# Cross products of fields in seven even passes, without a separate rest pass

## The chip, the cores and the metric

One core of a Trainium2 chip runs the kernel. The metric is the device time of one execution in microseconds (us), the median over the runs; less is better.

## The reference

For each of 512 samples, 39 fields are looked up in 39 tables (16 floats each), so `e` is 512 x 39 x 16. Two layers of products follow, and a small network:

```python
# _cin(e, [W0, W1]); X0 = e, Xi = e at first
z = jnp.einsum('bmd,bnd->bdmn', X0, Xi)
z = z.reshape(z.shape[0], z.shape[1], M0 * mi)
Xi = jnp.einsum('bdp,po->bod', z, W)      # W0: 39*39 -> 128, W1: 39*128 -> 128
...
z = jnp.sum(jnp.concatenate([x1, x2], axis=1), axis=-1)
h = jnp.maximum(jnp.concatenate([z, dense_ctx], axis=1) @ W_top1 + b_top1, 0.0)
h = jnp.maximum(h @ W_top2 + b_top2, 0.0)
y = h @ W_top3
```

The first layer needs all products of two fields. They are symmetric, so W0 and its mirror are added, and each pair (f, f - distance) is needed for distances 0 to 19 only.

## The kernel before

**Tiling.** The batch is 4 tiles of 128 samples. A tile's fields lie as `left`: rows are fields (39, repeated three times and on to 128 rows), columns are samples x 16 dimensions, 2048, in two halves of 1024, each half in two parts of 512 (`PARTS`). The first layer multiplies `left` elementwise with copies of itself shifted by a distance; with 3 blocks of 39 rows one product covers three distances. TensorE then contracts rows with the pair weights into `sums`, two banks for the two parts, over all passes of a half.

**Passes.** `BLOCKS, BLOCK = 3, 6`: pass i (0 to 5) takes the distances i, 6 + i and 12 + i in 117 rows. The distances 18 and 19 (`MORE`) are left over. Their first 11 fields (`EXTRA`) ride in rows 117 to 127 of passes 2 and 3; the other 28 fields of both (`REST_RUN`) make a seventh pass, the rest (`i == FULL`): 56 rows for the one column part from row 0, 56 rows for the other from row 64, 512 columns. So a half has seven passes, and there are eight halves.

**Transfers.** SyncE issues them in order, all from `left`. A ring copy (L538) fills 39 rows of a slot of `right`, six slots; a pass needs three, and a fourth (L541) for the 11 extra rows. The rest needs eight (L550) into `rest`. That is 28 a half. The first two passes of all take their factor from TensorE (`twist_fields`, `TWISTED`). Ahead of a tile's transfers SyncE waits for `left` (`wait_left_half`), ahead of a slot's refill for the product that used it.

**One pass.** VectorE multiplies (`multiply_pairs`: L680 in two parts for tile 0, L674 for the others, L665 for the rest). Tile 0 is contracted in fp32 as it is, one matmul a part. In tiles 1 to 3 ScalarE rounds the product (`round_product`, L800), VectorE takes the remainder (`take_remainder`, L689), and TensorE contracts three terms (`contract`, L1002). `prod`, `prod_hi` and `prod_lo` have three buffers each. At the end of a half ScalarE moves `sums` to `x1` (`keep_x1`, L810).

**Order.** `schedule()` writes one list of steps by ticks, one pass a tick; each engine runs its own steps of it in order. At tick n stand the product of pass n, the remainder of n - 1 and the contraction of n - 2, and behind them fillers by a credit: `wrap` (`copy_fields`) and `left` (L967) for the next tile, `fields` (L1083), `turn` (L1013) and `gram` (L1104) for the chunks of the half just done, the sums of layer 2 (`layer2`, L1121) and the network. In tile 0 the lookups of small tables are among them: `lanes` (L1161) on TensorE, a comparison on ScalarE, `pick` (L1178) on TensorE, `mask_blocks` (L606) and `add_blocks` (L618) on VectorE; `lanes`, `fields` and `turn` share one bank. GpSimd gathers the large tables by indirect transfers (L567).

Of the kernel before, what the change touches and what calls it, by code (L numbers as in the profile page):

```python
# [15 lines left out]
TILE = 128  # L16
# [15 lines left out]
REST_ROWS, REST_GROUP = len(MORE) * REST_RUN, 64  # L32

REST_DMAS = 2 * len(MORE) * 2
# [185 lines left out]
def build(nc, ids, tables, small, pick_ids, lane_block, twists, W0_pairs, W0_mirror, W1, dense_t, W_top1, b_top1, W_top2, b_top2,  # L220
# [17 lines left out]
    with ctx:  # L238
# [25 lines left out]
        tripled = sb("tripled", [TILE, DIM, COPIES])  # L264
        twist_sb = sb("twist_sb", [RUN_ROWS, TWISTED, RUN_ROWS])
# [3 lines left out]

        rest = [[sb(f"rest{i}_{side}", [ROWS, BANK]) for side in range(2)] for i in range(2)]  # L270
# [107 lines left out]
        rest_cleared, rest_in = sem("rest_cleared"), [sem(f"rest_in{i}") for i in range(2)]  # L378
# [24 lines left out]
        def rest_rows(part):  # L403
            return slice(part * REST_GROUP, part * REST_GROUP + REST_ROWS)

        def products_at(n, part):

            whole_passes = min(n, HALVES * PASSES)
            parted = whole_passes - whole_passes // PASSES
            now_parted = n < HALVES * PASSES and n % PASSES < FULL  # L410
            return n + parted * (PARTS - 1) + (part + 1 if now_parted else 1)
# [4 lines left out]
        def ring_number(t, s, i):  # L416

            return (t * HALVES + s) * FULL + i - TWISTED

        def pass_dmas(i):  # L420
            return BLOCKS + (i in MORE)

        def ring_in(n, i):

            return 16 * pass_dmas(i) * (n // RING + 1)

        def rest_number(t, s):
            return t * HALVES + s
# [50 lines left out]
        def tripled_part(t, fs, ds):  # L479

            from_emb = emb[t % 2][:, :, :].rearrange("b f d -> b d f")[:, ds, fs]
            copies = BLOCKS + (fs.start < EXTRA)
            first = tripled[:, ds, fs]
            to = bass.AP(first.tensor, first.offset, [list(first.ap[0]), list(first.ap[1]), [FIELDS, copies], list(first.ap[2])])
            return to, from_emb.unsqueeze(2).to_broadcast([TILE, ds.stop - ds.start, copies, fs.stop - fs.start])
# [19 lines left out]
        def _(sp):  # L505
# [66 lines left out]
        def _(dve):  # L572
# [78 lines left out]
            def multiply_pairs(s):  # L651
# [278 lines left out]
        def _(pe):  # L930
# [50 lines left out]
            def contract(s):  # L981
# [4 lines left out]
                if i == FULL and part > 0:  # L986
                    return
# [299 lines left out]
```

## Time and profile before

| | |
|---|---|
| median of 3 runs | 254.41 us (253.95 to 255.34) |
| the profiled execution | 253.64 us, span 251.8 us |
| TensorE matmul busy | 224.1 us (89%) |
| VectorE busy | 161.1 us (64%) |
| ScalarE busy | 118.6 us (47%) |
| GpSimd busy | 106.1 us (42%) |
| mean granted clock of TensorE | 0.959 |
| transfers of SyncE's queue | 33.13 MB, 46.5% of 16 engines' span |

The span runs from the first to the last instruction of one execution. PE is TensorE, PEld its weight loads, DVE VectorE, ACT ScalarE, SP SyncE, POOL GpSimd; "L538" is line 538 of the kernel, and a "q" behind an engine its queue of transfers. Matmuls are pipelined and their ends are modelled, so busy time includes some latency: back to back, starts are closer than durations say. The clock is given as a share of full speed.

### The profile page before, as it was taken

What the parts mean: (1) busy time and instruction counts of PE and PEld (TensorE: products, weight loads), DVE (VectorE), ACT (ScalarE), POOL (GpSimd) and SP (SyncE); (2) the same over time, 40 slices, a digit from 0 to 9 for tenths busy, and PEclk for the clock granted to TensorE, in tenths of its full rate; (3) what the DMA queues carried; (4) which work ended last, traced back from release to release, by engine and by line L of the source; (5) the groups of instructions that cost most, each with busy time, mean ns of one, the idle gap of its engine ahead of it and who ended that gap; (6) DMA issues with size and microseconds to landing.
All of it is one profiled execution on the core that took longest, in us unless ns stands there. A gap on an engine that the chain in (4) does not pass through costs nothing.

```text
span 251.8 us, 4822 instructions
## 1 busy us (share of the span) xinstructions
PE 224.1 (89%) x1764; PEld 174.6 (69%) x1764; DVE 161.1 (64%) x205; ACT 118.6 (47%) x213; POOL 106.1 (42%) x103
## 2 busy tenths in 40 slices
PE   2979999885789599999999789999988898998996
PEld 2768964334365277798887568887846796886995
DVE  5399753936874687589657764996678277743101
ACT  1768132141323553765567453665676443654202
POOL 4777777877877788788788000000000000000000
PEclk9999999995789956999999999999999999999999
DMA  5999126546545664566366635553663466300000
GB/s 147 319 282 315 29 61 169 150 127 181 162 118 150 162 166 102 159 174 168 96 185 153 159 96 176 163 136 109 178 175 97 133 167 165 93 13 1 3 0 0
DMA packets 18479, 34.26 MB, mean 136 GB/s; under 512 B 5923, under 2 KB 8705, under 8 KB 18456
## 3 DMA queue, kind: packets, MB, share of 16 engines
q1 hardware_dynamic: 15288, 33.13, 46.5%
q0 software_dynamic: 3168, 0.82, 2.9%
q8 instruction: 14, 0.23, 0.4%
q14 instruction: 9, 0.07, 0.1%
HBM read 7.50 MB, written 0.00 MB: 30 GB/s over the span
## 4 chain that ended last, share of the span: by engine, by line
SPq 47%; PE 31%; DVE 7%; DMA 7%; issue 5%; ACT 2%; DVEq 0%
SPq L538 29%; SPq L550 15%; PE top_bank L1121 7%; PE sums L1002 7%; DMA right<-left 5%; PE turn_bank L953 3%; SPq L541 2%; PE wides L1104 2%; DVE gram L606 2%; DVE emb L618 1%; DVE prod L674 1%; PE top_bank L1178 1%; PE wides L967 1%; PE wides L1178 1%; DVE prod_lo L689 1%
## 5 line engine op out<-in xcount | busy, mean ns | idle before, releaser
L567 POOL DMA_INDIRECT emb<-tbl,ids_sb x99 | 105.9, 1070 | 32.6 <-issue 29.9
L674 DVE TENSOR_TENSOR prod<-left,right 117x1024 f32<-117x1024 f32 (+1 forms) x36 | 44.1, 1224 | 29.3 <-DMA right<-left 27.6
L800 ACT CAST prod_hi<-prod 117x1024 fp32r<-117x1024 f32 (+2 forms) x42 | 41.8, 994 | 24.2 <-DVE prod L674 21.4
L689 DVE TENSOR_TENSOR prod_lo<-prod,prod_hi 117x1024 fp32r<-117x1024 f32 (+2 forms) x42 | 47.9, 1141 | 2.1 <-ACT prod_hi L800 2.1
L1121 PE MATMUL top_bank<-gram,w_sb 128*128 128x128 f32 x312 | 38.0, 277 | 0.0
L1002 PE MATMUL sums<-prod_hi,pair_hi 117*128 117x512 f32 (+2 forms) x84 | 36.1, 463 | 2.0 <-DVE prod_lo L689 1.3
L1121 PEld LDWEIGHTS top_bank<-gram,w_sb 128*128 128x128 f32 x312 | 36.1, 192 | 1.7 <-issue 1.4
L1002 PE MATMUL sums<-prod_lo,pair_hi 117*128 117x512 f32 (+2 forms) x84 | 32.2, 409 | 0.0
L1002 PE MATMUL sums<-prod_hi,pair_lo 117*128 117x512 f32 (+2 forms) x84 | 32.2, 409 | 0.0
L837 ACT COPY gram<-wides 128x320 f32<-128x320 f32 x60 | 21.3, 439 | 17.7 <-PE wides L1104 14.8
L1002 PE MATMUL sums<-prod,x 117*128 117x512 f32 (+2 forms) x56 | 27.7, 655 | 0.3 <-DVE prod L665 0.3
L1104 PEld LDWEIGHTS wides<-blocks,turned 32*128 32x128 f32 x512 | 16.5, 194 | 5.9 <-issue 5.1
L1002 PEld LDWEIGHTS sums<-prod_hi,pair_hi 117*128 117x128 f32 (+2 forms) x84 | 15.5, 196 | 5.9 <-issue 2.3
L1104 PE MATMUL wides<-blocks,turned 32*128 32x80 f32 x512 | 19.0, 287 | 0.3 <-DVE turned L722 0.3
L680 DVE TENSOR_TENSOR prod<-left,right 117x512 f32<-117x512 f32 (+1 forms) x20 | 13.0, 689 | 8.3 <-DMA right<-left 8.2
L1013 PE MATMUL turn_bank<-eye_sb,x 128*128 128x128 f32 x60 | 9.8, 287 | 9.5 <-DVE blocks L711 4.9
L1002 PEld LDWEIGHTS sums<-prod_lo,pair_hi 117*128 117x128 f32 (+2 forms) x84 | 15.5, 196 | 3.7
L1013 PEld LDWEIGHTS turn_bank<-eye_sb,x 128*128 128x128 f32 x60 | 7.0, 146 | 14.6 <-issue 9.2
L1002 PEld LDWEIGHTS sums<-prod_hi,pair_lo 117*128 117x128 f32 (+2 forms) x84 | 15.7, 198 | 1.7
L618 DVE TENSOR_REDUCE emb<-gram 128x64 f32<-128x512 f32 (+2 forms) x18 | 16.0, 891 | 0.2
L665 DVE TENSOR_TENSOR prod<-rest,rest 120x512 f32<-120x512 f32 x8 | 5.5, 692 | 15.5 <-DMA rest<-left 14.4
L881 ACT ACTIVATE h<-turn_bank,lane_block_sb 128x512 f32<-128x512 f32 (+1 forms) x9 | 5.9, 652 | 19.8 <-PE turn_bank L1161 19.8
(116 smaller groups left out, 261.9 us busy)
## 6 DMA issues: line engine op xcount, KB each, us to landing
right<-left SPq DMA_DIRECT2D x138, 156.0 KB
rest<-left SPq DMA_DIRECT2D x64, 56.0 KB
emb<-tbl,ids_sb POOLq DMA_INDIRECT x99
gram<-small SPq DMA_DIRECT2D x3, 256.0 KB, 4.3
wt<-W_top SPq DMA_DIRECT2D x1, 768.0 KB
right<-left SPq DMA_DIRECT2D x16, 44.0 KB
wt<-W_top SPq DMA_DIRECT2D x1, 512.0 KB
gram<-small SPq DMA_DIRECT2D x2, 240.0 KB, 2.8
```

What stands on the lines that cost most here:

```text
L538: sp.dma_start(right[place][j * FIELDS:(j + 1) * FIELDS, :], columns[first:first + FIELDS, :]).then_inc(right_in[place], 16)
L550: sp.dma_start(rest[u % 2][side][rows, :], columns[first:first + REST_RUN, quad_columns(part)]).then_inc(rest_in[u % 2], 16)
L567: nc.gpsimd.indirect_dma_start(emb[t % 2][:, f, :], None, tables[f], bass.IndirectOffsetOnAxis(ap=ids_sb[:, t, f:f + 1], axis=0)).then_inc ...
L618: nc.vector.tensor_reduce(emb[t % 2][:, f:f + n, :], by_block(picked_flat[i % PICKED], i).rearrange("b f h d -> b f d h"), mybir.AxisListT ...
L674: nc.vector.tensor_tensor(to[rows, :], left[t % 2][rows, half(h)], factor[rows, :], ALU.mult).then_inc(products_ready, 1)
L689: nc.vector.tensor_tensor(prod_lo[n % LOS][rows, cols], prod[n % PRODS][rows, cols], prod_hi[n % HIS][rows, cols].bitcast(F32), ALU.subtra ...
L800: copy(prod_hi[n % HIS][rows, cols], prod[n % PRODS][rows, cols]).then_inc(hi_ready, 1)
L837: last = copy(*gram_out(s, g, h))
L1002: last = mm(sums[:, quad_columns(p)], weights[from_rows, i, :], moving[from_rows, cols], start=(i == 0 and at == 0), stop=(i == PASSES - 1 ...
L1013: last = transpose(turn_bank[:, c * MAPS:(c + 1) * MAPS], x1[:, chunk_columns(q * QUAD + c)], eye_sb[:, :])
L1104: last = mm(wides[g][:, first:first + cols], turned[n % 2][rows, c, :], blocks[n % 2][rows, c, :, :].rearrange("p b m -> p (b m)"), start= ...
L1121: last = mm(top_bank[:, 0:TILE], w1_sb[:, m, :], gram[t % 2][:, m, :], start=(m == 0), stop=(m == FIELDS - 1))
```

## The change

The distances are split evenly once more: `BLOCKS, BLOCK = 3, 7`. Pass k takes distances k, 7 + k and 14 + k; pass 6 would reach 20, so it has two blocks only, 78 rows. `ORDER` puts it first in each half. The extra rows, the rest pass, its four cleared buffers and its transfers go; all seven passes use the ring of six slots. Lookups and the parts of tile 0 stay.

```diff
@@ sizes
-BLOCKS, BLOCK = 3, 6
-RUN_ROWS = BLOCKS * FIELDS
-ROWS = 128
-EXTRA = ROWS - RUN_ROWS
-COPIES = ROWS + 8
-MORE = {2: BLOCKS * BLOCK, 3: BLOCKS * BLOCK + 1}
-FULL = BLOCK
-PASSES = FULL + 1
-REST_RUN = FIELDS - EXTRA
-REST_ROWS, REST_GROUP = len(MORE) * REST_RUN, 64
-REST_DMAS = 2 * len(MORE) * 2
+BLOCKS, BLOCK = 3, 7
+ROWS = BLOCKS * FIELDS
+LAST_ROWS = 2 * FIELDS
+ORDER = (6, 0, 1, 2, 3, 4, 5)
+PASSES = len(ORDER)
@@ buffers
-        tripled = sb("tripled", [TILE, DIM, COPIES])
+        tripled = sb("tripled", [TILE, DIM, ROWS])
-        rest = [[sb(f"rest{i}_{side}", [ROWS, BANK]) for side in range(2)] for i in range(2)]
@@ helpers
         def pass_rows(i):
-            return slice(0, REST_GROUP + REST_ROWS if i == FULL else ROWS if i in MORE else RUN_ROWS)
+            return slice(0, LAST_ROWS if ORDER[i] == BLOCK - 1 else ROWS)
         def ring_number(t, s, i):
-            return (t * HALVES + s) * FULL + i - TWISTED
+            return number(t, s, i) - TWISTED
+        def pass_blocks(i):
+            return BLOCKS - 1 if ORDER[i] == BLOCK - 1 else BLOCKS
+        def ring_in(n):
+            return sum(16 * pass_blocks((u + TWISTED) % PASSES) for u in range(n % RING, n + 1, RING))
@@ copy_fields
-            copies = BLOCKS + (fs.start < EXTRA)
...
@@ SyncE
-                    for i in range(FULL):
+                    for i in range(PASSES):
                         r = ring_number(t, s, i)
                         if r < 0:
                             continue
-                        place = r % RING
                         if r >= RING:
-                            sp.wait_ge(products_ready, products_done(number(t, s, i) - PASSES))
-                        for j in range(BLOCKS):
-                            first = FIELDS - BLOCK * j - i
-                            sp.dma_start(right[place][j * FIELDS:(j + 1) * FIELDS, :], columns[first:first + FIELDS, :]).then_inc(right_in[place], 16)
-                        if i in MORE:
-                            first = FIELDS - MORE[i]
-                            sp.dma_start(right[place][RUN_ROWS:ROWS, :], columns[first:first + EXTRA, :]).then_inc(right_in[place], 16)
-                    u = rest_number(t, s)
-                    sp.wait_ge(rest_cleared, 4)
-                    if u >= 2:
-                        sp.wait_ge(products_ready, products_done(number(t, s, FULL) - 2 * PASSES))
-                    for part in range(PARTS):
-                        for j, distance in enumerate(MORE.values()):
-                            rows = slice(part * REST_GROUP + j * REST_RUN, part * REST_GROUP + (j + 1) * REST_RUN)
-                            for side, first in enumerate((EXTRA, FIELDS + EXTRA - distance)):
-                                sp.dma_start(rest[u % 2][side][rows, :],
-                                             columns[first:first + REST_RUN, quad_columns(part)]).then_inc(rest_in[u % 2], 16)
+                            sp.wait_ge(products_ready, products_done(r - RING + TWISTED))
+                        for j in range(pass_blocks(i)):
+                            first = FIELDS - BLOCK * j - ORDER[i]
+                            sp.dma_start(right[r % RING][j * FIELDS:(j + 1) * FIELDS, :], columns[first:first + FIELDS, :]).then_inc(right_in[r % RING], 16)
@@ VectorE
-            for sides in rest:
-                for side in sides:
-                    nc.vector.memset(side[:, :], 0.0).then_inc(rest_cleared, 1)
...
-                if i == FULL:
-                    u = rest_number(t, h)
-                    dve.wait_ge(rest_in[u % 2], 16 * REST_DMAS * (u // 2 + 1))
-                    nc.vector.tensor_tensor(to[rows, 0:BANK], rest[u % 2][0][rows, :], rest[u % 2][1][rows, :], ALU.mult).then_inc(products_ready, 1)
-                    return
@@ remainder; ScalarE's rounding likewise
-                cols = slice(0, BANK if s[3] == FULL else WIDE)
...
@@ contract
-                if i == FULL and part > 0:
-                    return
...
-                for at, (weights, moving) in enumerate(used):
-                    for p in range(PARTS) if i == FULL else (part,):
-                        from_rows, cols = (rest_rows(p), slice(0, BANK)) if i == FULL else (rows, quad_columns(p))
-                        last = mm(sums[:, quad_columns(p)], weights[from_rows, i, :], moving[from_rows, cols], start=(i == 0 and at == 0),
-                                  stop=(i == PASSES - 1 and at == len(used) - 1))
...
+                cols, k = quad_columns(part), ORDER[i]
+                hi, lo = prod_hi[n % HIS][rows, cols], prod_lo[n % LOS][rows, cols]
+                terms = [(pair_w, prod[n % PRODS][rows, cols])] if whole(t) else [(pair_hi, hi), (pair_lo, hi), (pair_hi, lo)]
+                for at, (weights, moving) in enumerate(terms):
+                    last = mm(sums[:, cols], weights[rows, k, :], moving, start=(i == 0 and at == 0),
+                              stop=(i == PASSES - 1 and at == len(terms) - 1))
+                last.then_inc(contracted, 1)
```

The weights and the twist matrices are laid out for the new distances on the host. Product counts (`products_at`) follow, and the transposes into `left` write 117 rows.

## Rows read from the trace of the kernel before

**Rows 1.** The page, busy shares and the chain that ended last by line.
```profile
PE 224.1 (89%) x1764; PEld 174.6 (69%) x1764; DVE 161.1 (64%) x205; ACT 118.6 (47%) x213; POOL 106.1 (42%) x103
...
SPq L538 29%; SPq L550 15%; PE top_bank L1121 7%; PE sums L1002 7%; DMA right<-left 5%; PE turn_bank L953 3%; SPq L541 2%; PE wides L1104 2%; DVE gram L606 2%; DVE emb L618 1%; DVE prod L674 1%; PE top_bank L1178 1%; PE wides L967 1%; PE wides L1178 1%; DVE prod_lo L689 1%
```

**Rows 2.** The page, granted TensorE clock in 40 slices of 6.3 us, in tenths.
```profile
PEclk9999999995789956999999999999999999999999
```

**Rows 3.** Busy time by stretch: length, engines, mean clock, DMA share, GB/s; last, a gap.
```profile
34.40:55.80 21.40, 19.89 (x73) 9.30 (x71) 12.60 (x26) 5.14 (x9) 16.34 (x17) 1.00 0.52 142
55.80:84.30 28.50, 22.70 (x111) 13.10 (x111) 18.50 (x27) 8.69 (x15) 21.98 (x22) 0.82 0.57 156
84.30:111.00 26.70, 23.77 (x191) 18.91 (x192) 20.11 (x21) 15.32 (x27) 21.51 (x18) 0.81 0.56 149
111.00:134.50 23.50, 23.27 (x208) 19.84 (x207) 17.61 (x18) 13.74 (x26) 18.46 (x16) 1.00 0.55 148
134.50:157.90 23.40, 20.25 (x175) 16.11 (x176) 15.07 (x17) 12.44 (x24) 3.73 (x3) 1.00 0.54 147
157.90:183.50 25.60, 25.50 (x225) 21.59 (x226) 20.25 (x22) 16.11 (x29) 0.00 (x0) 1.00 0.53 148
183.50:205.10 21.60, 18.69 (x159) 14.07 (x158) 14.50 (x16) 11.74 (x20) 0.00 (x0) 1.00 0.50 142
205.10:228.60 23.50, 22.43 (x202) 18.63 (x200) 14.88 (x17) 11.92 (x23) 0.00 (x0) 1.00 0.36 88
...
55.80:59.20 3.40, 0.00 (x0) 0.00 (x0) 1.89 (x3) 1.94 (x3) 2.68 (x3) 0.73 0.66 194
```

**Rows 4.** Timeline, SyncE's queue: start, length, line, transfers and their count.
```profile
45.65 6.63 SPq L550 DMA_DIRECT2D rest<-left  x8
...
52.39 7.07 SPq L538 DMA_DIRECT2D right<-left  x9
```

**Rows 5.** Who waited for whom: us in total, times, the longest.
```profile
DVE prod L674 <- DMA right<-left: 27.6, 26, 2.7
DVE prod L665 <- DMA rest<-left: 14.4, 7, 2.9
DVE prod L680 <- DMA right<-left: 8.2, 6, 3.2
...
SPq L538 <- DVE prod L674: 3.6, 6, 1.0
```

**Rows 6.** Timeline, TensorE after its gaps; in brackets the idle time before.
```profile
59.25 2.08 PE L1178 MATMUL top_bank<-gram,later_hot 128*128 128x128 f32 x8 [3.46 <-DVE gram L606]
66.28 0.44 PE L1083 MATMUL turn_bank<-eye_sb,left 39*128 39x39 f32 x4 [1.44 <-ACT later_hot L885]
87.23 0.63 PE L1013 MATMUL turn_bank<-eye_sb,x 128*128 128x128 f32 x4 [3.00 <-ACT x L810]
```

**Rows 7.** Timeline, TensorE: a full pass and a rest pass, split, then plain.
```profile
151.72 0.47 PE L1002 MATMUL sums<-prod_hi,pair_hi 117*128 117x512 f32 x1 [0.70 <-DVE prod_lo L689]
...
153.20 3.74 PE L1121 MATMUL top_bank<-gram,w_sb 128*128 128x128 f32 x32
156.87 0.50 PE L1002 MATMUL sums<-prod_hi,pair_hi 56*128 56x512 f32 x2
...
157.75 2.50 PE L1121 MATMUL top_bank<-gram,w_sb 128*128 128x128 f32 x20
...
54.66 1.13 PE L1002 MATMUL sums<-prod,x 56*128 56x512 f32 x4 [0.28 <-DVE prod L665]
...
76.13 1.88 PE L1002 MATMUL sums<-prod,x 128*128 128x512 f32 x4
```

**Rows 8.** Groups by shape: engine, operation, count; busy us, mean ns; idle time before.
```profile
L674 DVE TENSOR_TENSOR prod<-left,right 117x1024 f32<-117x1024 f32 x24 | 29.4, 1224 | 21.4 <-DMA right<-left 19.8 <-PE sums L1002 1.3 <-DVE prod_lo L689 0.3
L689 DVE TENSOR_TENSOR prod_lo<-prod,prod_hi 117x1024 fp32r<-117x1024 f32 x24 | 29.2, 1218 | 0.8 <-ACT prod_hi L800 0.8
...
L665 DVE TENSOR_TENSOR prod<-rest,rest 120x512 f32<-120x512 f32 x8 | 5.5, 692 | 15.5 <-DMA rest<-left 14.4 <-PE sums L1002 1.1
```

More of the change, by code:

```diff
@@ L377, in build @@
         right_in = [sem(f"right_in{i}") for i in range(RING)]
-        rest_cleared, rest_in = sem("rest_cleared"), [sem(f"rest_in{i}") for i in range(2)]
         products_ready = sem("products_ready")
@@ L400, in pass_rows @@
         def pass_rows(i):
-            return slice(0, REST_GROUP + REST_ROWS if i == FULL else ROWS if i in MORE else RUN_ROWS)
-        def rest_rows(part):
-            return slice(part * REST_GROUP, part * REST_GROUP + REST_ROWS)
+            return slice(0, LAST_ROWS if ORDER[i] == BLOCK - 1 else ROWS)
         def products_at(n, part):
[L408 to L411, printed above, removed]
+            parted = min(n, HALVES * PASSES)
+            return n + parted * (PARTS - 1) + (part + 1 if n < HALVES * PASSES else 1)
         def products_done(n):
@@ L481, in tripled_part @@
             from_emb = emb[t % 2][:, :, :].rearrange("b f d -> b d f")[:, ds, fs]
-            copies = BLOCKS + (fs.start < EXTRA)
-            first = tripled[:, ds, fs]
-            to = bass.AP(first.tensor, first.offset, [list(first.ap[0]), list(first.ap[1]), [FIELDS, copies], list(first.ap[2])])
-            return to, from_emb.unsqueeze(2).to_broadcast([TILE, ds.stop - ds.start, copies, fs.stop - fs.start])
+            to = tripled[:, :, :].rearrange("b d (c f) -> b d c f", c=BLOCKS)[:, ds, :, fs]
+            return to, from_emb.unsqueeze(2).to_broadcast([TILE, ds.stop - ds.start, BLOCKS, fs.stop - fs.start])
         def gram_out(s, g, h):
@@ L687, in take_remainder @@
                     dve.wait_ge(contracted, 2 * (n - LOS + 1))
-                cols = slice(0, BANK if s[3] == FULL else WIDE)
-                nc.vector.tensor_tensor(prod_lo[n % LOS][rows, cols], prod[n % PRODS][rows, cols],
-                                        prod_hi[n % HIS][rows, cols].bitcast(F32), ALU.subtract).then_inc(lo_ready, 1)
+                nc.vector.tensor_tensor(prod_lo[n % LOS][rows, :], prod[n % PRODS][rows, :],
+                                        prod_hi[n % HIS][rows, :].bitcast(F32), ALU.subtract).then_inc(lo_ready, 1)
             def keep_left(s):
@@ L798, in round_product @@
                     act.wait_ge(contracted, 2 * (n - HIS + 1))
-                cols = slice(0, BANK if s[3] == FULL else WIDE)
-                copy(prod_hi[n % HIS][rows, cols], prod[n % PRODS][rows, cols]).then_inc(hi_ready, 1)
+                copy(prod_hi[n % HIS][rows, :], prod[n % PRODS][rows, :]).then_inc(hi_ready, 1)
             def keep_x1(s):
@@ L966, in fill_left @@
                 for at in range(WIDE_D):
-                    last = transpose(wides[g][0:ROWS, at * TILE:(at + 1) * TILE], tripled[:, g * WIDE_D + at, 0:ROWS], eye_sb[:, :])
+                    last = transpose(wides[g][0:ROWS, at * TILE:(at + 1) * TILE], tripled[:, g * WIDE_D + at, :], eye_sb[:, :])
                 last.then_inc(wide_full[g], 1)
@@ L978, in twist_fields @@
                     cols = quad_columns(part)
-                    mm(wides[i][rows, cols], twist_sb[:, i, rows], left[0][0:RUN_ROWS, cols], start=True, stop=True).then_inc(twisted, 1)
+                    mm(wides[i][rows, cols], twist_sb[:, i, rows], left[0][:, cols], start=True, stop=True).then_inc(twisted, 1)
             def contract(s):
@@ L1232 @@
     W0 = np.asarray(inputs["L0_rec_W0"]).reshape(FIELDS, FIELDS, MAPS)[order][:, order]
-    one, two, there = [np.zeros((ROWS, PASSES), np.int64) for _ in range(3)]
-    for k in range(FULL):
-        for j in range(BLOCKS):
-            for f in range(FIELDS):
-                one[j * FIELDS + f, k], two[j * FIELDS + f, k], there[j * FIELDS + f, k] = f, (f - BLOCK * j - k) % FIELDS, 1
-        for f in range(EXTRA):
-            if k in MORE:
-                one[RUN_ROWS + f, k], two[RUN_ROWS + f, k], there[RUN_ROWS + f, k] = f, (f - MORE[k]) % FIELDS, 1
-    for part in range(PARTS):
-        for j, distance in enumerate(MORE.values()):
-            for f in range(EXTRA, FIELDS):
-                row = part * REST_GROUP + j * REST_RUN + f - EXTRA
-                one[row, FULL], two[row, FULL], there[row, FULL] = f, (f - distance) % FIELDS, 1
-    there = there[:, :, None] > 0
-    twists = np.zeros((RUN_ROWS, TWISTED, BLOCKS, FIELDS), np.float32)
+    k, j, m = np.meshgrid(np.arange(PASSES), np.arange(BLOCKS), np.arange(FIELDS), indexing="ij")
+    one, two, there = [a.transpose(1, 2, 0).reshape(ROWS, PASSES) for a in (m, (m - BLOCK * j - k) % FIELDS, BLOCK * j + k < FIELDS // 2 + 1)]
+    there = there[:, :, None]
+    twists = np.zeros((ROWS, TWISTED, BLOCKS, FIELDS), np.float32)
     for i in range(TWISTED):
@@ L1252 @@
             for f in range(FIELDS):
-                twists[(f - BLOCK * j - i) % FIELDS, i, j, f] = 1.0
+                twists[(f - BLOCK * j - ORDER[i]) % FIELDS, i, j, f] = 1.0
     W_top1 = np.zeros((3 * 128, HID1), np.float32)
@@ L1263 @@
         "lane_block": lane_block.astype(np.float32),
-        "twists": twists.reshape(RUN_ROWS, -1),
+        "twists": twists.reshape(ROWS, -1),
         **{f"tbl_{f}": np.asarray(inputs[f"tbl_{f}"]) for f in range(FIELDS)},
```

14 lines of the change are left out of this document (2 added, 12 removed).

## The prediction

> **What bounds the kernel now.** I read the page first: busy shares and the chain that ended last [rows 1]. They disagree. TensorE is busy for 89% of the span, yet the chain runs for 29% + 15% + 2% of the span through three lines of SyncE's queue that only issue transfers: L538 and L541 (the shifted copies into the ring) and L550 (the copies for the rest). The line of granted clock shows a second trouble: two dips, near 60 to 70 us and near 88 to 98 us [rows 2].
>
> Then the stretches between the evictions of x1, one for each half of a tile [rows 3]. Idle time of TensorE is length minus busy: 1.51, 5.80, 2.93, 0.23, 3.15, 0.10, 2.91 and 1.07 us, 17.7 us in all. Two stretches (111 to 134.5 and 157.9 to 183.5) are full; the halves between them are not. In the second and third stretch the mean clock is 0.82 and 0.81. With 1.2 and 2.4 GHz as the only levels, the low one held for 2 x 0.18 x 28.5 = 10.3 us and 2 x 0.19 x 26.7 = 10.1 us. Of the first, about 2 x 0.27 x 3.4 = 1.8 us fell into a stretch with no matmul (the last of [rows 3]). The other 8.5 us did the work of 4.2, the 10.1 us that of 5.1: 9.3 us are lost to the low clock.
>
> What does TensorE wait for? SyncE issues 28 transfers a half: 18 for six passes, 2 for the extra rows of passes 2 and 3, 8 for the rest. Nine ring copies took 7.07 us, 0.786 us each, and eight rest copies 6.63 us, 0.83 each [rows 4]: 20 x 0.786 + 8 x 0.83 = 22.4 us a half, against halves of 21.4 to 28.5 us. SyncE itself waited for a free ring slot only 3.6 us in that row [rows 5]. It is nearly always issuing. VectorE waits 27.6 us for ring copies and 14.4 us for the rest's [rows 5]. So SyncE's issue rate is the bound of the light halves, and TensorE of the full ones. The large gaps of TensorE follow from that: 3.46 us before 59.25 (a lookup whose mask stands on VectorE behind a product that waits for its transfer) and 3.00 us before 87.23 (a turn of x1, behind `spread_fields` and a rounding that both stand behind late products) [rows 6]. Both dips of the clock begin around the two gaps of 3 us and more.
>
> **The change, part by part.** (a) *Transfers.* Six passes of 3 and one of 2 are 20 transfers a half, 155 in all where 218 were (5 of the 160 are the twisted passes'). That is 20 x 0.786 = 15.7 us a half, 6.7 us less. TensorE's shortest half holds 18.7 us of work [rows 3], so SyncE falls behind TensorE as a bound. The bytes go from 3,344 to 20 x 156 = 3,120 KB a half.
>
> (b) *Ring.* Seven passes now share six slots, so an issue waits for the product six passes back. A pass takes about 3 us, so there are some 15 us for an issue and landing of 2.4 + 3 us. Cost nothing, hidden by those passes; if VectorE stood still the cost would be one landing, about 3 us, once. The two-transfer pass is put first in each half, where data are needed soonest: at most 0.8 us earlier, counted as nothing.
>
> (c) *TensorE pays for it.* The rest was one pass in which both column parts lie in separate 64-row groups. The rest pass of tile 2 starts at 156.87 and the next work at 157.75: 0.88 us. The full pass before it goes from 151.72 to 153.20: 1.48 us [rows 7]. The two parts' records come in pairs, so they did run side by side. Replacing it costs 0.60 us a half, six times in tiles 1 to 3. In tile 0 the pass is plain fp32: 1.13 us against 1.88 us [rows 7], 0.75 us twice. Sum: 6 x 0.60 + 2 x 0.75 = 5.1 us more work. That the new pass has 78 rows in place of 117 gives nothing: the 56-row and 117-row passes differ by the pairing, each matmul still streams 512 columns.
> Here the Trainium skill speaks against the change: "TensorEngine Tiling (Array Packing)", section "Performance Considerations", has contractions of at most 64 rows run as two row tiles at once. Up to twofold speed by its overview would make a full pass of 1.48 us cost 0.74 us when packed, so 4.4 us lost on the six splits and not 3.6; the trace has 0.88 us, which I use.
>
> (d) *VectorE and ScalarE.* The seventh product and remainder become full width. A full product is 1.224 us, a full remainder 1.218, the rest's product 0.692 [rows 8], and its remainder has that size too: 1.224 + 1.218 - 2 x 0.69 = 1.06 us more VectorE a half in tiles 1 to 3, and 0.69 us more in tile 0 (two parts in place of one). ScalarE's rounding doubles its columns as well, by less than VectorE's product does; it is behind no wait of rows 5. The busiest VectorE half shows 20.25 us in 25.6 [rows 3]; with 1.06 more it stays under TensorE. The exception is 84.3 to 111: VectorE there is 20.11 us, 21.2 after, while TensorE's work is 23.77 - 5.1 + 0.6 = 19.3 us. Consecutive VectorE operations overlap a little (busy time sums their overlap), so I take about 2 us of waiting there. Four memsets before the first ids arrive and shorter copies into `tripled` (3 repeats for 4 in the first part) lie beside other work: nothing, at most 0.3 us gain.
>
> (e) *Twist.* The first twisted pass is the 78-row one; its matmul streams the same columns. Nothing. Rounding tile 0's weights (896 columns) is unchanged. The schedule of steps is the same, since there are seven passes a half either way.
>
> (f) *Stalls that go.* With transfers early, the order inside each engine and the eviction of x1 are late next. I keep 0.5 us of the 1.51; 3.1 of the 5.80 (the 1.44 us before 66.28, between a lane spread and `fields`, which share a bank, and 1.7 for smaller waits of that kind and of the lookup chain); 2.5 of the 2.93 (case (d) and the turn behind `spread_fields`); 0.3 of 0.23; 1.4 of 3.15; 0.1; 1.4 of 2.91; 0.3 of 1.07. That is 9.6 us kept, 8.1 gone. Bounds: all 17.7 go, or half of 8.1 stays. These shares are an estimate; the sizes are from [rows 3, 6].
> *Clock.* The two dips should go with the gaps of 3.46 and 3.00 us. But the first dip goes on at 0.7 and 0.8 in the slices of 63 to 75 us [rows 2], behind the 1.44 us gap, which I keep. I leave a dip of 3.4 us there (an estimate, by those two digits), worth 1.7. So 9.3 - 1.7 = 7.6 us come back. Bounds: 9.3 and 2.
>
> *Sum*, on the profiled execution: 251.8 - 8.1 - 7.6 + 5.1 = 241.2 us of span, and 1.8 us around it (253.64 - 251.8) gives 243.0 us. The profiled execution lies 0.8 us under the median of the runs, which would put it at 243.8; against that stand 0.8 us of the sooner first transfer and 0.3 of copies in (b) and (d). I take **242.8 us**, 11.6 us (4.6%) under 254.41.
>
> **Rivals.** *More is won.* All idle time since 34.4 us and the whole low clock go: 251.8 - 17.7 - 9.3 + 5.1 + 1.8 = 231.7 us is the floor; halfway there is 237. For it: VectorE has room in six of eight halves. Against: evictions and bank sharing leave gaps in any schedule.
>
> *The waits move.* Products, rounding and remainders pass through three buffers in order, and the lookups of tile 0 interlock with them; a lookup gap of over 2 us stays and so does one dip of the clock. Half of the 15.7 us comes: 251.8 - 7.9 + 5.1 + 1.8 = 250.8 at worst, 248 if a third of the rest still comes. For it: VectorE is above TensorE in one half. Against: 27.6 + 14.4 us of VectorE's waits are for transfers, and name no other engine.
>
> *TensorE was the bound already.* The chain followed SyncE only because both kept step, and the idle time belongs to evictions and lookups. Then nothing is won, the unpacked rest costs its 5.1 us in full: 251.8 + 5.1 + 1.8 = **258.7 us, slower**. It decides as soon as less than 5.1 us of idle time and low clock come back. For it: two halves are 99% busy. Against: the 3.46 us and 3.00 us gaps, followed back, lead to late transfers. The Trainium skill, in "Trainium Kernel Development and Optimization" (the note on reading a trace above its quick reference), calls matmul busy time a bad metric because matmuls are pipelined, and prefers weight-load busy; that is 69% here against 89%, so the page takes from this rival and I leave it little.
>
> *The transfers themselves bound.* Then fewer issues don't matter, only 7% fewer bytes. 155 x 39 rows x 4 kB is 24.8 MB; at the mean 149 GB/s of 84 to 134 us [rows 3] it takes 166 us, ending at 34.4 + 166 = 200 us with at most two passes behind it; my forecast has the last eviction near 218 us. So even at that mean they don't bound. This, or a ring that holds SyncE back (so that the change only trades one wait for another), is the case of no change, 253 to 255 us.
>
> **How the numbers follow.** Forecast 0.58 (242.8, its own range 239 to 246); more is won 0.10; waits move 0.20; no change 0.05; slower 0.07. Leaving out the extreme tenth on either side of these gives 236.5 to 250. A measurement of this kernel tells about 0.5% (1.3 us) from no change. Faster by more than that is 0.88, within it 0.05, slower 0.07.
>
> **What would show it.** In the profile after: SyncE's lines drop out of most of the chain and TensorE's take their place; VectorE's waits for ring copies fall from 36 us (L674 and L680) to under 10; SyncE's own waits for a product rise to tens of us; no dip of the clock near 90 us, a short one at most near 65; contraction passes of 1.4 to 1.5 us all seven times. The idle time of TensorE from 34 to the last eviction should be near 10 us. It is wrong if VectorE still waits for transfers over 20 us, if the gaps of over 2 us stay with another name behind them, or if a full pass costs TensorE more than 1.5 us.

## The result and the profile after

The changed kernel takes 239.84 us (median of 4 runs, 238.84 to 241.97) against 254.69 us (4 runs): a ratio of 0.9429, 95% interval 0.9353 to 0.9504. The forecast was 242.8 us. Its profiled execution took 241.97 us with a span of 240.1; the sum had 243.0. It is the slowest of the four: the others have spans of 237.0 to 238.8 us, and a mean clock of 0.986 to 0.993 where it has 0.979, so its rows may show more time lost than the median run loses.

The page: busy shares, the granted clock in 40 slices of 6 us, and the chain that ended last, by engine and by line.
```profile
PE 223.0 (93%) x1764; PEld 175.5 (73%) x1764; DVE 164.3 (68%) x203; ACT 119.0 (50%) x213; POOL 122.4 (51%) x103
...
PEclk9999999999799999999999999959999999999999
...
POOL 49%; PE 31%; issue 14%; POOLq 2%; DMA 2%; DVE 1%; ACT 1%; DVEq 0%; ACTq 0%
POOL emb L530 49%; PE sums L950 9%; PE top_bank L1068 8%; PE wides L1051 4%; POOLq L228 2%; PE wides L919 2%; PE turn_bank L960 1%; PE top_bank L1078 1%; DMA emb<-tbl,ids_sb 1%; PE turn_bank L1030 1%; DMA ids_sb<-ids 1%; PE top_bank L1088 1%; PE top_bank L1079 1%; PE turn_bank L980 1%; PE top_bank L1080 1%
```
SyncE is gone from the chain, as forecast. But TensorE did not take its place: half the chain is now L530, GpSimd's gathers, which the chain of [rows 1] does not show at all and my prediction never names. Their 99 instructions grew from 105.9 to 122.2 us.

Stretches between evictions of x1, against [rows 3]: length, busy time of PE, PEld, DVE, ACT, POOL, clock, DMA share, GB/s.
```profile
34.00:54.90 20.90, 20.57 (x75) 9.70 (x73) 15.02 (x30) 5.05 (x9) 16.28 (x16) 1.00 0.62 172
54.90:78.30 23.40, 21.10 (x111) 11.62 (x110) 19.16 (x27) 8.53 (x15) 18.34 (x16) 0.93 0.63 171
78.30:98.30 20.00, 19.23 (x188) 15.59 (x189) 19.56 (x21) 15.07 (x27) 17.47 (x9) 1.00 0.65 185
98.30:122.30 24.00, 24.00 (x211) 20.82 (x209) 18.43 (x18) 13.91 (x25) 19.73 (x15) 1.00 0.68 181
122.30:142.40 20.10, 20.10 (x174) 16.33 (x173) 16.93 (x16) 12.57 (x23) 16.75 (x12) 1.00 0.61 171
142.40:174.40 32.00, 28.02 (x226) 24.60 (x225) 19.41 (x19) 16.25 (x30) 10.07 (x10) 0.89 0.24 63
174.40:194.10 19.70, 19.08 (x159) 14.50 (x158) 16.81 (x16) 11.87 (x20) 0.00 (x0) 1.00 0.64 172
194.10:217.00 22.90, 22.90 (x202) 19.45 (x202) 13.46 (x14) 12.27 (x24) 0.00 (x0) 1.00 0.19 52
```
Against the eight stretches of before (21.4, 28.5, 26.7, 23.5, 23.4, 25.6, 21.6, 23.5 us) the second half of tile 0 gives 5.1 us, the first halves of tiles 1, 2 and 3 give 6.7, 3.3 and 1.9, and one half takes 6.4 back: 25.6 became 32.0. In it TensorE stood 4.0 us and ran part of the rest at the low clock. Idle time of TensorE over the eight is 8.0 us, of which 4.0 in that one.

The waits: who waited for whom, us in total, times, the longest.
```profile
ACT tripled L733 <- DMA emb<-tbl,ids_sb: 14.1, 2, 8.7
DVE tripled L608 <- DMA emb<-tbl,ids_sb: 10.5, 2, 8.2
DVE prod L634 <- DMA right<-left: 5.1, 6, 1.3
PE wides L919 <- DVE tripled L608: 4.0, 1, 4.0
DVE prod L628 <- DMA right<-left: 1.9, 2, 1.5
```
The same for SyncE's queue:
```profile
SPq L511 <- DVE left L654: 26.7, 2, 24.3
SPq L514 <- DVE prod L628: 5.3, 8, 1.0
SPq L514 <- DVE prod L634: 2.1, 4, 0.8
```
VectorE's waits for ring copies fell from 27.6 + 8.2 + 14.4 us [rows 5] to 7.0. SyncE now waits for the next tile's `left` (26.7 us) and little for a slot (7.4 us).

The timeline shows what holds the long half: tile 3's second `wrap` waits for gathers, and `left` for it, at the low clock afterwards (16 transposes in 3.77 us; 1.91 us elsewhere).
```profile
156.65 0.67 DVE L608 COPY tripled<-emb 128x600 f32<-128x600 f32 x1 [8.22 <-DMA emb<-tbl,ids_sb]
...
157.38 3.77 PE L919 MATMUL wides<-eye_sb,tripled 128*117 128x128 f32 x16 [3.98 <-DVE tripled L608]
```

### The profile page after: what moved, and what is told of

The parts are those of the page before. It is cut to its first block, busy times and chain, and to the rows that moved or that the text cites. A ratio compares the mean times of both kernels' runs of the same rounds, so it can differ in the third digit from the quotient of the medians.

```text
span 240.1 us, 4753 instructions
## 1 busy us (share of the span) xinstructions
PE 223.0 (93%) x1764; PEld 175.5 (73%) x1764; DVE 164.3 (68%) x203; ACT 119.0 (50%) x213; POOL 122.4 (51%) x103
## 4 chain that ended last, share of the span: by engine, by line
POOL 49%; PE 31%; issue 14%; POOLq 2%; DMA 2%; DVE 1%; ACT 1%; DVEq 0%; ACTq 0%
POOL emb L530 49%; PE sums L950 9%; PE top_bank L1068 8%; PE wides L1051 4%; POOLq L228 2%; PE wides L919 2%; PE turn_bank L960 1%; PE top_bank L1078 1%; DMA emb<-tbl,ids_sb 1%; PE turn_bank L1030 1%; DMA ids_sb<-ids 1%; PE top_bank L1088 1%; PE top_bank L1079 1%; PE turn_bank L980 1%; PE top_bank L1080 1%
## 5 line engine op out<-in xcount | busy, mean ns | idle before, releaser
L530 POOL DMA_INDIRECT emb<-tbl,ids_sb x99 | 122.2, 1234 | 32.6 <-issue 29.9
L642 DVE TENSOR_TENSOR prod_lo<-prod,prod_hi 117x1024 fp32r<-117x1024 f32 (+1 forms) x42 | 51.3, 1222 | 20.2 <-ACT prod_hi L752 20.1
L752 ACT CAST prod_hi<-prod 117x1024 fp32r<-117x1024 f32 (+1 forms) x42 | 44.4, 1057 | 7.9 <-DVE prod L628 6.5
L950 PE MATMUL sums<-prod_hi,pair_hi 117*128 117x512 f32 (+1 forms) x84 | 37.2, 443 | 0.1
L950 PE MATMUL sums<-prod_hi,pair_lo 117*128 117x512 f32 (+1 forms) x84 | 33.2, 395 | 0.0
L950 PE MATMUL sums<-prod_lo,pair_hi 117*128 117x512 f32 (+1 forms) x84 | 33.2, 395 | 0.0
L789 ACT COPY gram<-wides 128x320 f32<-128x320 f32 x60 | 21.3, 440 | 16.8 <-PE wides L1051 16.8
L950 PE MATMUL sums<-prod,x 117*128 117x512 f32 (+1 forms) x56 | 28.6, 639 | 0.0
L950 PEld LDWEIGHTS sums<-prod_hi,pair_hi 117*128 117x128 f32 (+1 forms) x84 | 15.9, 190 | 3.7 <-ACT x L762 1.0
L950 PEld LDWEIGHTS sums<-prod_lo,pair_hi 117*128 117x128 f32 (+1 forms) x84 | 15.8, 188 | 3.7
L950 PEld LDWEIGHTS sums<-prod_hi,pair_lo 117*128 117x128 f32 (+1 forms) x84 | 15.9, 189 | 1.8
L770 ACT COPY turned<-turn_bank 128x512 f32<-128x512 f32 x14 | 8.2, 587 | 11.1 <-PE turn_bank L960 10.8
```

The costliest lines, as they stand in the source:

```text
L530: nc.gpsimd.indirect_dma_start(emb[t % 2][:, f, :], None, tables[f], bass.IndirectOffsetOnAxis(ap=ids_sb[:, t, f:f + 1], axis=0)).then_inc ...
L642: nc.vector.tensor_tensor(prod_lo[n % LOS][rows, :], prod[n % PRODS][rows, :], prod_hi[n % HIS][rows, :].bitcast(F32), ALU.subtract).then_ ...
L752: copy(prod_hi[n % HIS][rows, :], prod[n % PRODS][rows, :]).then_inc(hi_ready, 1)
L770: copy(turned[n % 2][:, :, :].rearrange("p c n -> p (c n)"), turn_bank[:, :]).then_inc(turn_out, 1)
L789: last = copy(*gram_out(s, g, h))
L950: last = mm(sums[:, cols], weights[rows, k, :], moving, start=(i == 0 and at == 0), stop=(i == PASSES - 1 and at == len(terms) - 1))
```

## The experiments

**Fewer gathers.** Tile 3 gathers no small tables (its rows for those 19 fields are tile 1's).
```diff
+    gather_from = [n_small] * TILES
-                for f in range(n_picked[t], FIELDS):
+                for f in range(gather_from[t], FIELDS):
```


> The changed kernel without the 19 gathers of small tables for tile 3 (tile 3 then uses tile 1's rows for those fields). Theory 1 (the gathers became the bound of one stretch): the 4.0 us gap of TensorE and its dip of the clock near 158 us go, span 233 to 235 us where the changed kernel's profile had 240.1. Rival (the stretch of 32 us from 142 to 174 us has another cause, the order of finishing steps or layer 2's sums): the span stays above 238.


235.70 us, span 233.9. The long half of the changed kernel, from the same eviction to the same eviction, is full and short:
```profile
142.70:168.10 25.40, 25.40 (x225) 22.37 (x224) 19.64 (x19) 16.17 (x29) 0.00 (x0) 1.00 0.25 74
```
So the late gathers cost 32.0 - 25.4 = 6.6 us of that half: 4.0 us of standing and the rest at the low clock. The whole span is 240.1 - 233.9 = 6.2 us shorter, of the same size. Theory 1 holds. Against the median of the changed kernel the single run is 4.1 us faster (239.84 to 235.70): the other executions probably lose less to late gathers than the profiled one.

**Thin ring copies.** From tile 1 on a sixteenth of the bytes, stale products.
```diff
+                            wide = slice(0, 64 if t else WIDE)
-   sp.dma_start(right[r % RING][j * FIELDS:(j + 1) * FIELDS, :], columns[first:first + FIELDS, :])
+   sp.dma_start(right[r % RING][j * FIELDS:(j + 1) * FIELDS, wide], columns[first:first + FIELDS, wide])
```


> The changed kernel with ring copies of 64 columns in place of 1024 from tile 1 on: the same number of issues and waits, a sixteenth of the bytes; products of stale data. Question 1: what stretches GpSimd's gathers, from 0.94 us to 1.97 and up to 5.96? If the ring copies' packets do it, nearly all gathers from tile 1 on take 0.94 to 0.98 us and GpSimd ends near 135 to 140 us, not 155; if VectorE's operations do it, the stretch stays at 20 us or more in total. Question 2: do the bytes bound anything? By my theory not: SyncE's issues take 0.74 us as before, and the time falls by the gathers' gap alone, span 232 to 236; if the bytes bound, below 230.


242.44 us, span 240.6. The group of the gathers (instructions, busy us, mean ns):
```profile
L531 POOL DMA_INDIRECT emb<-tbl,ids_sb x99 | 121.7, 1229 | 32.6 <-issue 29.9 <-DMA ids_sb<-ids 2.7
```
121.7 us of 122.2: the packets of the ring copies do not stretch the gathers. And 14.5 MB in place of 32.5 made nothing faster: tiles 1 to 3 have halves of 20.0, 24.0, 20.1, 30.4, 19.8 and 22.9 us, and the half with the gathers is the only one that differs from the changed kernel's by over 0.1 us. It begins at 144.4 us and not at 142.4 (the first ring copy already came 2.5 us later), and the gathers do not move with it, so they are less late; the profiles with another order and with five slots, further down, have it begin at 143.9 and 145.1 us and take 30.4 us too. So bytes bound nothing in the changed kernel. My expectation of a shorter span rested on the gathers getting faster, and fell with it.

**Thin remainders.** VectorE's remainder on 64 columns in tiles 1 and 2, from the seventh split pass on: 22 of the 42 remainders (stale remainders are contracted).
```diff
+                cols = slice(0, 64 if 2 * LOS <= split_number(n) and s[1] < TILES - 1 else WIDE)
-                nc.vector.tensor_tensor(prod_lo[n % LOS][rows, :], prod[n % PRODS][rows, :], ...
+                nc.vector.tensor_tensor(prod_lo[n % LOS][rows, cols], prod[n % PRODS][rows, cols], ...
```


> The changed kernel with VectorE's remainder cut to 64 of 1024 columns in tiles 1 and 2 from the seventh split pass on (stale remainders are contracted; same counts and waits). The run with thin ring copies left GpSimd's gathers at 121.9 us busy, so their packets do not stretch the gathers. Theory 2: a gather is held up while VectorE works back to back (the one of 5.96 us ran beside five VectorE operations without a break). Then, with VectorE idle half the time, few gathers after 90 us exceed 1.3 us, none 2 us, GpSimd's busy time falls from 122 to 105 us or less and its last gather starts before 143 us; the gap before 157 us and the clock's dip go, span 233 to 236. Rival (gathers slow each other down, or something else on GpSimd): busy time stays above 118 us.


235.08 us, span 233.3.
```profile
L530 POOL DMA_INDIRECT emb<-tbl,ids_sb x99: 943/947/2642, 3.1 to 143.3; - x99
```
The columns here are min/median/max ns and the first and last start. The last gather starts at 143.3 us (154.3 in the changed kernel), the longest takes 2.6 us (5.96), busy time is 111.7 us for all of GpSimd. I had expected 105 and no gather over 2 us, so the size was off; the direction and the span were as theory 2 says. (Of the 6.8 us of span, 1.2 lie in the second half of tile 0, where nothing was changed and the clock stayed full.) The half that was 32.0 us is 25.4:
```profile
142.00:167.40 25.40, 25.40 (x225) 22.37 (x224) 13.69 (x19) 16.23 (x29) 2.17 (x2) 1.00 0.26 76
```
In the changed kernel's timeline the gather of 5.96 us stood beside this row of VectorE, products and remainders with a copy and no break between them, and ended 0.8 us after the last of them:
```profile
93.17 1.21 DVE L642 TENSOR_TENSOR prod_lo<-prod,prod_hi 117x1024 fp32r<-117x1024 f32 x1
94.31 0.67 DVE L608 COPY tripled<-emb 128x600 f32<-128x600 f32 x1
94.89 1.22 DVE L628 TENSOR_TENSOR prod<-left,right 117x1024 f32<-117x1024 f32 x1
96.03 1.22 DVE L642 TENSOR_TENSOR prod_lo<-prod,prod_hi 78x1024 fp32r<-78x1024 f32 x1
97.16 1.22 DVE L628 TENSOR_TENSOR prod<-left,right 117x1024 f32<-117x1024 f32 x1
...
93.25 5.96 POOL L530 DMA_INDIRECT emb<-tbl,ids_sb  x1 [0.30 <-issue]
...
154.27 0.94 POOL L530 DMA_INDIRECT emb<-tbl,ids_sb  x1 [0.30 <-issue]
```
The last row is the last gather; VectorE stood from 148.4 to 156.65 us, and each gather in that time took 0.94 to 0.95 us. So VectorE's work stretches the gathers: 122.2 us of them in the changed kernel, 111.4 with half of the remainders thin. The Trainium skill ("SBUF — State Buffer", section "Who interferes with whom") says that a VectorE instruction with two inputs in SBUF, as products and remainders are, contends with a GpSimd instruction that reads SBUF. The two runs agree with that rule; which of a gather's steps waits they do not show.

**One tick later.** Tile 3's `wrap` and `left` at tick 10, not 9.
```diff
-PREPARE_AT = {1: 8, 2: 6, 3: 9}
+PREPARE_AT = {1: 8, 2: 6, 3: 10}
```


> The changed kernel, with tile 3's wrap, left and what follows one tick later in the step list (10 in place of 9). Theory 1: after the change GpSimd's gathers of tile 3 are the last to arrive (VectorE and ScalarE waited 8.2 and 8.7 us for them near 150 us, TensorE stood still for 4.0 us and ran at the low clock behind it), so one more pass ahead of the wait, some 3 us of work, covers most of the gap: gap under 1.5 us, no dip near 158 us, and 3 to 6 us less than the changed kernel in the same state. Rival: the gap only moves on by a tick, or the later left leaves tile 3's first transfers late: within 1 us of the changed kernel, with waits of VectorE for ring copies at the start of tile 3.


243.78 us, ratio to before 0.9569 (0.9464 to 0.9674). The interval just overlaps the changed kernel's, but each of the four runs (242.74 to 245.65) is slower than every run of the changed kernel. The rival was right, and more than that. VectorE runs two ticks ahead of TensorE, stopped at the `wrap` all the same (7.4 us), and then tile 3's first product waited for its copies, TensorE after it:
```profile
169.76 1.22 DVE L628 TENSOR_TENSOR prod<-left,right 78x1024 f32<-78x1024 f32 x1 [4.10 <-DMA right<-left]
172.26 0.47 PE L950 MATMUL sums<-prod_hi,pair_hi 117*128 117x512 f32 x1 [2.15 <-DVE prod_lo L642]
```
The half that follows, among the stretches between evictions, ran at a clock of 0.78 and took 22.8 us against 19.7:
```profile
173.70:196.50 22.80, 22.78 (x157) 17.42 (x157) 19.25 (x18) 12.03 (x21) 0.00 (x0) 0.78 0.64 182
```
**Wrap beside left.** `wrap` two ticks later, its second part in `left`'s tick.
```diff
-PREPARE_AT = {1: 8, 2: 6, 3: 9}
+PREPARE_AT = {1: 8, 2: 6, 3: 11}
-    return ([(0.0, 1, [("wrap", t, part, 0)]) for part in range(2)]
+    return ([(0.0, 1 - (t == TILES - 1) * part, [("wrap", t, part, 0)]) for part in range(2)]
```


> The changed kernel with tile 3's wrap two ticks later and its second part in the same tick as left, so that left itself is one tick later only. The run with all of it one tick later showed VectorE standing 7.4 us at the wrap, two ticks ahead of TensorE, and then 4.1 us for tile 3's first ring copies. Theory: VectorE now makes one more product and remainder before it stops, the wait shortens by 2 to 3 us, TensorE has no gap before left; but the ring copies still come late for tile 3: 236 to 241 us. Rival: the lateness of the gathers is fixed and any order only moves the wait: 240 to 244 us.


240.35 us, ratio 0.9455 (0.9399 to 0.9511): no different from the changed kernel. The half with the gathers fell to 26.6 us, but the next had a clock of 0.85 and took 22.8 us. Both orders move the lateness of the gathers about; neither removes it. The time lies in the ranges of both theories and does not decide between them.

**One more lookup group.** Three small tables of tile 3 are looked up by TensorE, three gathers go.
```diff
+LATE_GROUPS = 1
-    n_picked = [n_small] * PICKED_TILES + [0] * (TILES - PICKED_TILES)
+    n_picked = [n_small] * PICKED_TILES + [n_late]     # n_late = 3
```


> The changed kernel with three more small tables of tile 3 looked up by TensorE (one more lookup group), and three gathers fewer on GpSimd. Theory 1 and 2 (GpSimd's gathers, stretched by VectorE, end the stretch of 142 to 174 us): three gathers at some 1.5 us are 4.6 us, the gap of 4.0 us before left nearly goes and the dip of the clock with it; the group costs TensorE about 1.5 us and VectorE 1.7 us. Net 3 to 5 us less than the changed kernel: 235 to 237.5 us. Rival (the wait has other causes too, or the group adds a wait of its own between lookup and layer 2's sums in tile 1): 239 us or more.


238.79 us, ratio 0.9330 (0.9256 to 0.9404), the lowest median of all complete kernels; its interval overlaps the changed kernel's 0.9353 to 0.9504, so the 1 us between them is not settled. I had expected 235 to 237.5 us, and the rival 239 or more.
```profile
55.70:82.20 26.50, 24.14 (x122) 14.45 (x123) 20.20 (x30) 9.50 (x18) 20.71 (x20) 0.87 0.57 158
82.20:102.80 20.60, 19.45 (x188) 15.18 (x187) 20.15 (x21) 14.96 (x26) 17.55 (x11) 1.00 0.70 185
147.00:172.40 25.40, 25.40 (x225) 22.40 (x224) 18.90 (x19) 16.21 (x29) 1.61 (x2) 1.00 0.26 71
```
The half that was 32.0 us, the last row, is full at 25.4 us: the whole 6.6 us saved. About half of it is paid back in tile 0: 26.5 us where the changed kernel has 23.4, of which the clock (0.87 against 0.93) holds 6.9 us at the low level against 3.3.

**Two more groups.** The same with `LATE_GROUPS = 2`, six tables.


> As the one before with two more groups, six gathers fewer (9 us of GpSimd). The gap is covered twice over, so the second group only costs: 236 to 239 us by theory 1, about 1.5 us above the run with one group. Rival (one group isn't enough, as VectorE's extra work stretches the gathers further): the second group is the better, 234 to 236 us.


244.75 us, ratio 0.9593 (0.9499 to 0.9688). The second group falls into tile 1, where its lane spread and a turn of x1 share a bank, and TensorE stands (timeline):
```profile
84.77 0.63 PE L962 MATMUL turn_bank<-eye_sb,x 128*128 128x128 f32 x4 [2.92 <-issue]
```
Neither theory named that wait. One group is enough, the second costs.

**Empty issues.** Eight transfers of 32 bytes behind each half's copies.
```diff
+                    for extra in range(8):
+                        at = ((t * HALVES + s) * 8 + extra) * 8
+                        sp.dma_start(spare[0:1, at:at + 8], eye_sb[0:1, 0:8]).then_inc(spare_in, 16)
```


> The changed kernel with eight transfers of 32 bytes added behind each half's ring copies, so that SyncE issues 28 a half again while the bytes stay. Theory 1 (SyncE's issue rate, 0.79 us each, was what the old kernel waited for): 22 us of issuing a half is back, the halves of 20 us lengthen to 22 or more, VectorE waits over 20 us for ring copies, and the time is 250 to 259 us. Rival (it was the bytes or the packets of the 28 copies): small transfers cost next to nothing, and it stays below 243 us.


246.17 us, ratio 0.9635 (0.9534 to 0.9736): between the theory and its rival, some 6 us over the changed kernel. VectorE waits 27.2 us for ring copies, as expected; but the halves of 20 us did not lengthen to 22 or more, and nearly all of the loss lies in the second half of tile 0:
```profile
56.40:87.90 31.50, 25.03 (x111) 14.03 (x111) 21.27 (x30) 8.49 (x15) 24.59 (x23) 0.78 0.55 154
87.90:108.00 20.10, 19.31 (x188) 15.45 (x189) 17.30 (x19) 15.15 (x26) 16.65 (x12) 1.00 0.53 146
```
The gathers were on time, so the half with them is 25.4 us again. Against the run with fewer gathers, which has no late gathers either, the span is 10.8 us longer (244.7 and 233.9), 1.0 of it ahead of the first ring copy: the empty issues cost some 10 us, and the late gathers that went hide part of it.

**Full dummies.** The eight in the old size, 28 rows of 512 columns.
```diff
+                        row, col = extra % 4 * 32, extra // 4 * BANK
+                        sp.dma_start(spare[row:row + 28, col:col + BANK], w1_flat[row:row + 28, col:col + BANK]).then_inc(spare_in, 16)
```


> The changed kernel with the old kernel's eight extra transfers a half in their full size (28 rows x 512 columns, from w1_sb to a spare buffer), so issues and bytes are those of before and more. The run with eight transfers of 32 bytes gave 246.2 us, under the 250 to 259 that issue slots alone were to give. If the rest of what the old kernel lost lies in the bytes, this run is 5 us or more above that one (251 to 260); if bytes cost nothing, 245 to 248 us.


253.38 us (one run; 254.55 for the old kernel beside it). SyncE's queue in the two runs, the empty ones first:
```profile
54.37 17.19 SPq L517 DMA_DIRECT2D right<-left  x20
71.61 5.52 SPq L521 DMA_DIRECT2D spare<-eye_sb  x8
...
77.24 17.52 SPq L517 DMA_DIRECT2D right<-left  x20
```
```profile
53.56 17.21 SPq L518 DMA_DIRECT2D right<-left  x20
70.82 6.62 SPq L525 DMA_DIRECT2D spare<-w_sb  x8
...
77.56 17.71 SPq L518 DMA_DIRECT2D right<-left  x20
```
From one half's start to the next are 22.9 and 24.0 us here, and 22.6 and 24.0 us on average. The small ones take 0.69 us of the queue each, the full ones 0.83. That 1.1 us a half lies in issuing, and over seven halves is some 8 us, about the 7.2 us between the runs. So the size matters through SyncE's queue; why a larger transfer holds it longer is not shown. Theory 1 stands with a longer slot: 0.85 us on average for each of 20 ring copies, where I had used 0.786. In the old kernel the halves' transfers start at 52.39, 76.13, 100.72, 124.19, 148.35, 172.40 and 195.63 us, 23.2 to 24.6 us apart (23.9 on average) and not 22.4. That is the mean half of the old kernel's tiles 1 to 3, 24.05 us: it is as long as TensorE's full halves, and its light halves had to wait. The empty issues leave 22.6 us, close to the 22.0 us of the mean half of tiles 1 to 3 without late gathers. So those tiles lost only 1.4 us by them.

**Short rest in the old kernel.** Two of the rest's eight transfers; the rest of its products stay zero.
```diff
-REST_DMAS = 2 * len(MORE) * 2
+REST_DMAS = 2
-                    for part in range(PARTS):
-                        for j, distance in enumerate(MORE.values()):
+                    for part in range(1):
+                        for j, distance in list(enumerate(MORE.values()))[:1]:
```


> The old kernel with two of the rest's eight transfers (the other rows stay cleared; those products are left out): 22 issues a half, and the packed rest pass stays on TensorE. By theory 1 the light halves fall from 23.4 and 21.6 us to about 19.5 and 19 us, the clock's dips near 60 and 90 us shrink, and GpSimd's gathers become the last to arrive as in the changed kernel: 235 to 241 us. Rival (the rest pass itself, its order or its products, held the old kernel): over 248 us.


240.76 us, span 239.0: 14 us for six issues a half, with all of the old passes kept. The light halves fell less than I said, to 20.3 and 21.0 us:
```profile
127.00:147.30 20.30, 19.98 (x175) 16.11 (x175) 16.00 (x16) 12.20 (x23) 12.31 (x11) 1.00 0.62 166
172.50:193.50 21.00, 18.79 (x159) 14.00 (x157) 16.14 (x17) 11.55 (x20) 0.00 (x0) 1.00 0.60 164
```
The gathers were not late: the last one started at 140.9 us, and the only waits for them (VectorE's 0.9 us, ScalarE's 4.0) are those of the first tile. The issues, with the bytes that went with them, are the main cause of the gain; the passes' new form is not.

**Order and ring.** The two-block pass last, and five ring slots.
```diff
-ORDER = (6, 0, 1, 2, 3, 4, 5)
+ORDER = (0, 1, 2, 3, 4, 5, 6)
```


> The changed kernel with the two-block pass last in each half in place of first (order 0 to 6). The first product of a half then waits for three transfers, not two. By the prediction this is worth at most 0.8 us where a product waits for its first transfers (tile 3's start, behind the late left): 240 to 241.5 us. Rival (the short pass ahead is what lets the halves begin without a gap): 243 us or more, with VectorE waiting over 3 us longer for ring copies.


```diff
-RING = 6
+RING = 5
```


> The changed kernel with five ring slots in place of six: an issue waits for the product five passes back. By the prediction the ring has some 15 us of room for an issue and landing of 5.4 us, so five slots still hide it: within 2 us of the changed kernel, SyncE's own waits for products up from 7 us. Rival (the ring is tight, and seven passes on six slots already cost something): VectorE waits over 15 us for ring copies, 244 us or more.


241.97 us, ratio 0.9444 (0.9359 to 0.9530), and 243.04 us (one run). The order is not told apart from the changed kernel's by these intervals. With five slots VectorE waits 7.3 us for ring copies (7.0 with six), and SyncE 7.2 us for slots (7.4): by the profile the ring of six has room to spare. The time itself lies 1.1 us above the changed kernel's slowest run; its ring copies begin at 36.5 us, 2.5 us later than in the changed kernel's profile, and tiles 1 to 3 together take 1.2 us less.

## Why the prediction came out as it did

**What bounds the kernel: right.** Empty issues, full dummies and the short rest show SyncE's issue rate as the bound of the old kernel; the old form with six issues fewer gained nearly as much as the whole change (13.8 us of 14.9). The slot was mis-sized: 22.4 us a half was 23.2 to 24.6.

**Step (a), transfers: right.** SyncE left the chain, VectorE's waits for copies went from 50.2 to 7.0 us.

**Step (b), ring and order: right** in that they cost nothing that can be told; but SyncE's own waits for a product did not rise to tens of us as I said they would. It waits for `left` instead.

**Step (c), TensorE's price: right for a pass, too high in the sum.** The last pass of tile 2's first half starts at 141.43 and the layer-2 sums behind it at 142.91: the 1.48 us of a full pass [rows 7]. The 78-row pass streams as long: its matmuls take 0.39 to 0.40 us, as those of 117 rows do.
```profile
141.43 0.48 PE L950 MATMUL sums<-prod_hi,pair_hi 117*128 117x512 f32 x1
...
142.91 2.40 PE L1068 MATMUL top_bank<-gram,w_sb 128*128 128x128 f32 x20
...
145.38 0.40 PE L950 MATMUL sums<-prod_hi,pair_lo 78*128 78x512 f32 x1
```
TensorE's busy time in tiles 1 to 3 rose by less than the 3.6 us of the sum: 133.9 us less 5.1 for the low clock [rows 3] is 128.8, and afterwards it is 130.7 with 25.4 us for the half that the gathers held up, so 1.9 more. Where the other 1.7 us went is not known. The packed pass was not measured anew: 0.88 against 1.48 us, a ratio of 1.7, stands beside the up to twofold rate of the Trainium skill ("TensorEngine Tiling (Array Packing)").

**Step (d), VectorE: the term failed twice.** The 2 us of waiting in the first half of tile 1 did not come (TensorE idle 0.77 us in 20.0). And VectorE without its waits for copies has an effect that I did not price: it stretches the gathers. The added work by itself does not: with full dummies VectorE is busy for 165.9 us (164.3 in the changed kernel) but waits 37.0 us for ring copies, and the gathers take 104.6 us, as in the old kernel.

**Step (f), stalls: mis-sized, both ways.** I kept 6.0 us of idle time in tiles 1 to 3 for causes inside the order; without the gathers' gap only 1.4 us stayed (0.77 + 0.62). In tile 0 I kept 3.6 and 2.6 stayed. The clock's remaining dip was put at 3.4 us in tile 0 and measured 2 x 0.07 x 23.4 = 3.3; the second dip, behind the gathers' gap, is in no term. The forecast for tiles 1 to 3 was 144.3 - 4.4 - 5.1 + 3.6 = 138.4 us and the profile has 138.7, but that is luck, errors that cancel: 4.6 us too much kept for stalls and 1.7 too much added for step (c), against 6.6 us of late gathers left out (138.4 - 4.6 - 1.7 + 6.6 = 138.7). GpSimd's queue is the step that my list of engines missed. Its 99 gathers follow each other 0.3 us apart from 3.2 us; at the old kernel's pace they ended 30 us before `left` of tile 3 and looked free. The change brought that `left` forward by some 11 us and pushed the last gather back by 16 (138.0 to 154.3 us).

**The rivals.** "More is won" describes the kernel without late gathers: 235.7 us, 4.0 over its floor of 231.7 and 1.3 under the 237 halfway. "The waits move" was right in kind, with the wrong engine: the new wait is for GpSimd's gathers. It is also one of the prediction's own signs of being wrong, a gap of over 2 us with another name behind it: 3.98 us. "Slower" would need under 5.1 us to come back, and 16.8 came (11.7 of span and the 5.1). Bytes as the bound are excluded for the changed kernel by the thin copies. For the old one no run changes the bytes alone; empty issues and full dummies put their share into the length of SyncE's slot.

## What to carry to other kernels

When one queue stops being the bound, look at every queue that was far from it, GpSimd's too: subtract from each the time by which its consumer will now come earlier. A queue that issues many transfers is costed by the distance between its starts over whole stages (0.85 us here), not by a burst (0.786). Here the stall moved when steps were reordered, and went only when its cause got smaller; each way to shrink it that kept all the work cost time elsewhere, in TensorE's clock or at a shared bank. And compare the stretches of two runs from the same event to the same event.

## What the runs showed of the hardware

An indirect gather on GpSimd takes 0.94 us while VectorE stands and up to 5.96 us beside uninterrupted VectorE work (7.68 us once, in the run with fewer gathers); a sixteenth of the bytes on SyncE's queue left this as it was (121.7 us of gathers), half of VectorE's remainders thin cut it to 111.4. A transfer holds SyncE's queue 0.69 us when it has 32 bytes, 0.83 us at 28 x 2 KB, 0.85 us at 39 x 4 KB. TensorE's clock was at its low level for 3.3 us of tile 0 behind the 1.44 us gap between lane spread and `fields` in the changed kernel, for 6.9 us behind the same gap with one more lookup group, and not at all with thin remainders, where the gap is 1.44 us too. So the length of that gap alone does not say what follows.

Open: which step of a gather VectorE holds up; why larger transfers hold SyncE's queue longer; why one more lookup group deepens tile 0's dip of the clock; and whether the kernel with that group is faster than the changed one.
